# Value copies on VectorE, query and key parts on GpSimd, in a one-core attention and expert kernel

### Which function is being tuned?

```python
scale = 1.0 / np.sqrt(hd)                      # 0.25
for i in range(H):
    q_rot = _apply_rotary(q[:, i], cos, sin)
    k_rot = _apply_rotary(k[:, i], cos, sin)
    att = jnp.einsum('btd,bsd->bts', q_rot, k_rot) * scale
    if cascade_bias is not None:
        att = att + cascade_w[i - 1] * cascade_bias
    att = jnp.where(causal, -jnp.inf, att)
    att = jax.nn.softmax(att, axis=-1)
    head_outputs.append(jnp.einsum('bts,bsd->btd', att, v[:, i]))
    cascade_bias = jnp.mean(att, axis=1, keepdims=True)
out = jnp.concatenate(head_outputs, axis=-1) @ Wproj
...
x = _layernorm(x + attention(x)); x = _layernorm(x + experts(x))
```

### Which lines change?

The copy of the values (`v_move`) goes from ScalarE to VectorE. For the 112 chunks of queries and keys after the first 16, `qk_less` and `qk_second` go from VectorE to GpSimd, where `qk_first` and `qk_third` already were, and `qk_first` there becomes a copy. The queries are no longer multiplied by 0.25: the factor stands in the two operations that read the scores, and the rows of ones in the stacks become rows of fours.

```diff
-    TWO_ONES = float(np.array([0x3f803f80], np.uint32).view(np.float32)[0])
+    TWO_FOURS = float(np.array([0x40804080], np.uint32).view(np.float32)[0])
...
-        qk_first=("POOL", 1.49), qk_less=("DVE", 0.76), qk_second=("DVE", 0.48), qk_third=("POOL", 1.13),
+        qk_first=("POOL", 1.25), qk_less=("POOL", 1.25), qk_second=("POOL", 1.25), qk_third=("POOL", 1.13),
...
-        v_move=("ACT", 0.49),
+        v_move=("DVE", 0.6),
...
-    FIRST_SIDE = dict(qk_sin=("POOL", 2.8), qk_first=("ACT", 0.5), qk_second=("ACT", 0.5), qk_third=("DVE", 0.61))
+    FIRST_SIDE = dict(qk_less=("DVE", 0.6), qk_sin=("POOL", 2.8), qk_first=("ACT", 0.5), qk_second=("ACT", 0.5), qk_third=("DVE", 0.61))
...
-                engine.activation(att_t[:, ring:ring + end - base], scores[:, base:end], EXP,
+                engine.activation(att_t[:, ring:ring + end - base], scores[:, base:end], EXP, scale=SCALE,
                                   accum_out=col_sum[:, n, j:j + 1]).then_inc(s_exp_b, 1)
...
-                        engine.activation(parts[:, n % NPARTS, 0, :], rotated[:, n % 2, :], COPY,
-                                          scale=SCALE if n // 2 % 2 == 0 else 1.0).then_inc(s["qk_first"], 1)
+                        engine.copy(parts[:, n % NPARTS, 0, :], rotated[:, n % 2, :]).then_inc(s["qk_first"], 1)
...
-                engine.memset(rows, TWO_ONES).then_inc(s_set_up, 1)
+                engine.memset(rows, TWO_FOURS).then_inc(s_set_up, 1)
...
-                    op0=ALU.add, op1=ALU.min, scale=-1.0, scalar=least if low else BIG, accum_out=least).then_inc(s_max, 1)
+                    op0=ALU.add, op1=ALU.min, scale=-SCALE, scalar=least if low else BIG, accum_out=least).then_inc(s_max, 1)
...
+                    elif kind == "v_move":
+                        m, quad = n // 2, n % 2
+                        r, slot = m // SLOTS, m % SLOTS
+                        dve.wait_ge(s["v_b"], nth["v_b", n])
+                        if r >= 2:
+                            dve.wait_ge(s_pv, ((r - 1) * SPAN - SLOTS + slot + 1) * TB)
+                        engine.tensor_copy(v_sb[:, r % 2, slot, quad * WB:(quad + 1) * WB], room).then_inc(s["v_move"], 1)
...
-                        engine.scalar_tensor_tensor(
-                            out=resid[:, b, :], in0=rotated[:, b, :], scalar=SCALE if n // 2 % 2 == 0 else 1.0,
-                            in1=parts[:, n % NPARTS, 0, :], op0=ALU.mult, op1=ALU.subtract).then_inc(s["qk_less"], 1)
+                        engine.tensor_tensor(resid[:, b, :], rotated[:, b, :], parts[:, n % NPARTS, 0, :],
+                                             ALU.subtract).then_inc(s["qk_less"], 1)
...
-                        engine.tensor_scalar(parts[:, n % NPARTS, 0, :], rotated[:, n % 2, :], SCALE if n // 2 % 2 == 0 else 1.0,
-                                             None, ALU.mult).then_inc(s["qk_first"], 1)
+                        engine.tensor_copy(parts[:, n % NPARTS, 0, :], rotated[:, n % 2, :]).then_inc(s["qk_first"], 1)
+                    elif kind == "qk_less":
+                        pool.wait_ge(s["qk_first"], nth["qk_first", n])
+                        pool.wait_ge(s["qk_third"], nth["qk_third", n - 2])
+                        engine.tensor_tensor(resid[:, n % 2, :], rotated[:, n % 2, :], parts[:, n % NPARTS, 0, :],
+                                             ALU.subtract).then_inc(s["qk_less"], 1)
+                    elif kind == "qk_second":
+                        pool.wait_ge(s["qk_less"], nth["qk_less", n])
+                        engine.tensor_copy(parts[:, n % NPARTS, 1, :], resid[:, n % 2, :]).then_inc(s["qk_second"], 1)
```

More of the change, by code:

```diff
@@ L89, in block_kernel @@
     NEG = 4
-    TWO_ONES = float(np.array([0x3f803f80], np.uint32).view(np.float32)[0])
+    TWO_FOURS = float(np.array([0x40804080], np.uint32).view(np.float32)[0])
+    assert SCALE * 4.0 == 1.0
     SWAP = [i ^ 1 for i in range(32)]
@@ L339, in block_kernel @@
         cascade=("DVE", 0.2), qk_a=("PE", 0.92), qk_b=("PE", 0.96), qk_turn=("DVE", 1.24), qk_cross=("POOL", 1.36), qk_sin=("POOL", 1.25),
-        qk_first=("POOL", 1.49), qk_less=("DVE", 0.76), qk_second=("DVE", 0.48), qk_third=("POOL", 1.13),
+        qk_first=("POOL", 1.25), qk_less=("POOL", 1.25), qk_second=("POOL", 1.25), qk_third=("POOL", 1.13),
         w_mean=("PE", 0.4), w_center=("DVE", 0.2), w_fold=("PE", 0.5), w_folded=("DVE", 0.2),
-        g_x=("PE", 0.95), g_turn=("DVE", 0.34), g_keep=("DVE", 0.12), v_a=("PE", 0.95), v_b=("PE", 1.0), v_move=("ACT", 0.49),
+        g_x=("PE", 0.95), g_turn=("DVE", 0.34), g_keep=("DVE", 0.12), v_a=("PE", 0.95), v_b=("PE", 1.0), v_move=("DVE", 0.6),
         f_pa=("PE", 0.96), f_pb=("PE", 0.96), f_add=("DVE", 0.61), f_stat=("DVE", 0.67), f_aggr=("DVE", 0.72),
@@ L1464, in scalar_program @@
                         load_x(act, engine, n)
[L1465 to L1471, removed]
                     elif kind == "f_chance":
@@ L1615, in vector_program @@
                                              ALU.subtract).then_inc(s["qk_third"], 1)
[L1616 to L1619, removed]
                     elif kind == "f_add":
```

### What did one profiled run look like?

The page is one execution under the profiler, slowest core; times in us unless marked ns, Lnnn a source line. Parts: engine busy times, 40 slices in busy tenths (PEclk is TensorE's granted clock), DMA queues, the critical chain, the costliest instruction groups (busy, mean ns, idle before and its releaser), DMA issues.

```text
span 3252.7 us, 93639 instructions
## 1 busy us (share of the span) xinstructions
PE 2918.5 (90%) x29668; PEld 1632.7 (50%) x29668; DVE 2689.2 (83%) x9877; ACT 3024.1 (93%) x8685; POOL 2003.8 (62%) x5210
## 2 busy tenths in 40 slices
PE   6799999999999989999999999899999999899874
PEld 3344444444555445555555545455555555455653
DVE  7677777777898888889889798888988988888854
ACT  4799999999999999999999999999999999999444
POOL 5567676776564566666656466666645645456376
PEclk9899999999999999999999999999999999999888
DMA  5333434333344334433553533344454443245654
GB/s 168 119 98 102 121 93 129 93 110 96 114 130 118 108 88 137 136 111 103 159 150 94 141 106 112 88 145 138 123 140 124 113 113 100 59 129 163 199 182 160
DMA packets 273807, 399.34 MB, mean 123 GB/s; under 512 B 57509, under 2 KB 173229, under 8 KB 273312
## 3 DMA queue, kind: packets, MB, share of 16 engines
q1 hardware_dynamic: 258064, 354.96, 37.2%
q0 software_dynamic: 14976, 37.34, 3.9%
q10 hardware_dynamic: 272, 1.05, 0.1%
HBM read 289.38 MB, written 104.40 MB: 121 GB/s over the span
## 4 chain that ended last, share of the span: by engine, by line
PE 33%; ACT 28%; issue 13%; DVE 12%; POOL 8%; DMA 3%; SPq 3%; ACTq 0%; POOLq 0%; DVEq 0%
ACT att_t L1445 14%; ACT att_a L1435 13%; PE scores L1253 8%; PE pv L1271 6%; DVE att_a L1562 5%; PE scores L1240 3%; PE side L1240 3%; PE side L1303 2%; PE scores L1255 2%; SPq L2065 1%; PE scores L1405 1%; PE scores L1303 1%; PE side L1318 1%; PE side L1405 1%; PE side L1330 1%
## 5 line engine op out<-in xcount | busy, mean ns | idle before, releaser
L1435 ACT ACTIVATE att_a<-att_a,neg_max 128x128 f32<-128x128 f32 (+7 forms) x2048 | 1820.7, 891 | 16.5 <-DVE neg_max L1562 16.0
L1445 ACT ACTIVATE att_t<-scores 128x1024 f32<-128x1024 f32 (+7 forms) x2048 | 1560.4, 762 | 30.9 <-PE scores L1255 29.4
L1253 PE MATMUL scores<-q_stack,k_stack 102*128 102x512 bf16 (+3 forms) x3072 | 837.5, 330 | 119.5 <-ACT att_t L1445 101.7
L1271 PE MATMUL pv<-att_t,v_sb 128*32 128x256 f32 (+7 forms) x16384 | 719.2, 293 | 8.8 <-DVE o_sb L1593 6.5
L1562 DVE CUSTOM_DVE_ANT_0 att_a<-scores,window 128x512 f32<-128x512 f32 (+3 forms) x1058 | 604.1, 582 | 142.6 <-ACT att_a L1435 74.5
L1562 DVE CUSTOM_DVE_ANT_0 att_a<-side,window 128x512 f32<-128x512 f32 (+3 forms) x990 | 574.0, 590 | 142.5 <-ACT att_a L1435 73.9
L1445 ACT ACTIVATION_READ_ACCUMULATOR att_t<-scores 128x1 f32 x2048 | 658.4, 322 | 0.0
L1435 ACT ACTIVATION_READ_ACCUMULATOR att_a<-att_a,neg_max 128x1 f32 x2048 | 647.5, 316 | 0.0
L1271 PEld LDWEIGHTS pv<-att_t,v_sb 128*32 128x32 f32 x16384 | 428.8, 109 | 361.0 <-issue 203.0
L1240 PE MATMUL scores<-k_stack,q_stack 99*128 99x512 bf16 (+3 forms) x1569 | 485.7, 330 | 28.9 <-DVE neg_max L1562 12.3
L1253 PEld LDWEIGHTS scores<-q_stack,k_stack 102*128 102x128 bf16 x3072 | 255.5, 97 | 501.7 <-ACT att_t L1445 320.0
(11 more groups left out here) (340 smaller groups left out, 4787.3 us busy)
## 6 DMA issues: line engine op xcount, KB each, us to landing
runner_r<-in_experts SPq DMA_DIRECT2D x137, 384.0 KB
of_proj<-in_xt SPq DMA_DIRECT2D x49, 1024.0 KB
qk_parts<-of_proj SPq DMA_DIRECT2D x128, 384.0 KB, 2.8
q_stack<-qk_parts SPq DMA_DIRECT2D x256, 96.0 KB
k_stack<-qk_parts SPq DMA_DIRECT2D x256, 96.0 KB
q_stack<-qk_parts SPq DMA_DIRECT2D x256, 64.0 KB
k_stack<-qk_parts SPq DMA_DIRECT2D x256, 64.0 KB
head_out<-o_sb SPq DMA_DIRECT2D x252, 64.0 KB
```

The costliest lines, as they stand in the source:

```text
L1253: engine.matmul(scores[:, c0:c1], ks[0:ROWS_B, j * P:(j + 1) * P], qs[0:ROWS_B, j * P + c0 - base:j * P + c1 - base], start=True, stop=True)
L1271: made = engine.matmul(pv[32 * c:32 * c + 32, 0:2 * P].rearrange("p (n r) -> p n r", r=STRIP)[:, j:TB, :], lhsT, w[:, 0:TB - j, c * STRIP: ...
L1435: engine.activation(taken, taken, EXP, scale=-1.0, bias=neg_max[:, n, i:i + 1], accum_out=row_sum[:, n, i:i + 1]).then_inc(s_exp_a, 1)
L1445: engine.activation(att_t[:, ring:ring + end - base], scores[:, base:end], EXP, accum_out=col_sum[:, n, j:j + 1]).then_inc(s_exp_b, 1)
```

### How long did it take before?

| what | value |
|---|---|
| median of 3 runs | 3245.33 us (3242.83 to 3251.55) |
| the profiled execution, its own time | 3254.45 us |
| its span in the profile | 3252.7 us |
| PE (TensorE matmuls) busy | 2918.5 us, 90% |
| DVE (VectorE) busy | 2689.2 us, 83% |
| ACT (ScalarE) busy | 3024.1 us, 93% |
| POOL (GpSimd) busy | 2003.8 us, 62% |
| ACT busy, 160 to 240 us | 80.00 of 80 us |
| ACT busy, 2800 to 3000 us | 199.28 of 200 us |
| ACT busy, 3000 to 3080 us | 38.07 of 80 us |
| largest shares of the chain of waits | PE 33%, ACT 28%, issue 13%, DVE 12%, POOL 8% |

### Faster or slower?

Run time stayed within half a per cent, down by 0.39%.

The changed kernel took 3235.03 us (median of 10 runs, 3232.43 to 3242.37) where the kernel before took 3247.85 us (10 runs, 3242.83 to 3251.55): a ratio of 0.9961, with a 95% interval of 0.9954 to 0.9969. It is faster by 12.8 us, where 30 us were forecast, and the time lies inside the stated range of 3195 to 3252 us. The profiled execution's own time is 3236.69 us; the one of before took 3254.45 us, more than any of its ten runs, so the two traces lie further apart than the medians.

A forecast was written before the change was run, and what follows sets the result against it. ScalarE was taken to bound the attention. From 3245 us, 37 us came off for the value copies leaving it and 7 us were added for GpSimd's long instructions and TensorE's closeness: 3215 us, range 3195 to 3252 us.

The forecast's parts named there:

- ScalarE bounds the attention: In the attention, ScalarE sets the time: busy 398.89 of 400 us from 400 to 800 us, against TensorE's 368.32.
- a copy is worth about its own duration, 37 us in all: On ScalarE, removing 64 value copies (42.8 us) saves their durations; 56/64 counts, as eight come before ScalarE is full: 37 us.
- seven us come off for TensorE's closeness and for GpSimd: In the attention, GpSimd's long instructions delaying logarithm and bias steps, and TensorE's closeness, cost 7 us of the gain.
- VectorE ends near 100 us lighter, which may shorten a few waits: VectorE gains 44 us of value copies, gives up 61 us of bf16 copies and 86 us of subtractions.
- GpSimd gets 246 us more and its long steps may come late: GpSimd takes two steps for 112 chunks, 246 us more, about 84% busy where dense; it has room but may delay column scores.
- the strongest way to a slower kernel: In the dense stretch, late `log` and `biased` steps add about 1 us wait in some 60 units: 3265 us; slower given 0.14.
- start and tail stay: Before and behind the attention, the time does not change.

### Why the time fell by 13 us and not by 30

**The main cause.** 54 of the 64 value copies left ScalarE in the stretch in which it has hardly any free time (52 us idle of 2936). They had taken 25.9 us of it, and about half of that became time: the attention ended 12.1 us earlier and the kernel took 12.8 us less, 3235.0 instead of 3247.9 us. With the order of every engine kept, and only ScalarE's copies cut from 512 to 8 columns, the kernel was 10.4 us faster than before; with the parts on GpSimd and the values left on ScalarE it was as before (ratio 1.0001, 0.9992 to 1.0010).

**The forecast: ScalarE bounds the attention.** Right. VectorE was relieved of 87 us there in the run with the parts moved alone, and the time did not move.

**The forecast: a copy is worth about its own duration, 37 us in all.** This is the step that failed, by its size; the second is the 7 us taken off for waits. In the attention ScalarE's busy time fell by 25.1 us, its idle time rose by 11.4 us and the start came 1.5 us later: 12 us, where 37 less 7 were forecast. ScalarE's instructions overlap in the record: a copy of 0.68 us began 0.20 us before its predecessor's end, and its successor began 0.46 us after the copy did. The sum should have used the distance between starts, 0.48 us a copy: 26 us. The Trainium skill, page "ScalarE: Activation LUTs", section "What ACT_TABLE_LOAD costs", says that back-to-back activations overlap by about 93 ns; the trace agrees that they overlap, and shows 0.20 us from the copy's start to the end of the accumulator's read before it.

**The forecast: seven us come off for TensorE's closeness and for GpSimd.** Too little: it was 11.4 us of new idle time. With the short copies in the unchanged order, ScalarE was busy 20.0 us less in the attention and the attention got 13.2 us shorter, so 6.8 us came back as idle time; ScalarE's waits for TensorE rose from 20.5 to 26.3 us and from 24 places to 46. TensorE, busy 93% of that stretch, stands close behind. With the values alone on VectorE nothing came back (52.0 us idle beside 52.2), in an attention that held 13.7 us less of TensorE's work; this fits, but two things differ there. In the changed kernel ScalarE's wait for VectorE rose as well, from 7.2 to 14.5 us. That wait stayed at 13.2 us when the copies on VectorE were cut to 159 ns, so the copies' length doesn't make it. Which other work in the new order does is open: it wasn't tried. A small part may be TensorE's granted clock, which goes between two levels, 1.2 and 2.4 GHz, and is given here as the mean share of the upper one: from 400 to 800 us it was 0.98 in the changed kernel's trace, where it was 1.00 before. Of 21 runs of the kernel before, the two at a share of 0.974 took 3254.6 and 3257.9 us and the two at 0.980 took 3245.4 and 3249.4 us. The ten runs of the changed kernel had 0.976 in the mean and those 21 had 0.9775, which makes some 2 us, an estimate from these runs.

**The forecast: VectorE ends near 100 us lighter, which may shorten a few waits.** The relief shortened nothing by itself. When the values alone went to VectorE, the attention ended 30 us earlier, but ten more expert tiles (62 gathers instead of 52) had found no place in it and came behind, where they made the tail 21.6 us longer: total ratio 0.9988 (0.9979 to 0.9997), and in a second order 1.0005. How much of the 30 us is owed to this work having left the attention is not shown. With the move of the parts to GpSimd added, 51 gathers lie in the tail: the attention is 18 us longer than with the values alone and the tail 27 us shorter, so the move of the parts, worth nothing by itself, adds some 9 us to the copies. Why the timetable then keeps those tiles inside the attention is not shown. It may be the room on VectorE; but the parts' move also changed GpSimd's entries in the table, and an attention without the copies on ScalarE offers less time for side work whatever VectorE carries. The two orders with the values alone, 60 and 62 gathers in the tail, speak against chance.

**The forecast: GpSimd gets 246 us more and its long steps may come late.** By durations GpSimd's steps for the parts took 99 us more (four steps, 399.0 us, instead of two, 299.7 us), and GpSimd's busy time rose by 47, as its other instructions took less. The copies were priced at 1.2 us and took 0.62, so the second part added half of what was forecast, and the first part fell by 0.9 us, from 1.51 to 0.62, where 0.3 was forecast. Nothing was late: ScalarE waited 0.9 us for GpSimd's words, and the strongest way to a slower kernel, new waits of a microsecond in each dense unit, did not happen. VectorE ended 51 us lighter instead of 100. By durations the moved instructions do make nearly 100, so the others took more of its time; two groups of them grew by some 13 us, and the rest is open.

**The forecast: start and tail stay.** Nearly: the first column exponential starts 1.5 us later, and the tail is 5.7 us shorter in these two traces, with one gather less in it. The kernel before and the one that differs from it only by short copies on ScalarE have the same work in the tail, and their tails differ by 2.6 us, so little can be read from this.

### What carries over to other kernels?

Price an instruction that leaves a full engine by the distance between the starts around it, not by its duration, and expect only part of it where the next engine is nearly as full: here 13.2 of 20.0 us arrived beside a TensorE that was busy 93%. Where a timetable fills gaps with side work, look at how much of that work moved behind the main loop before a half change is called worthless: the half that frees the bottleneck and the half that moves other work can each measure as almost nothing (ratios of 0.9988 and 1.0001 here) and still be worth 0.9961 together.

### What did the hardware show?

GpSimd's time for one shape depends much on the operation: on 128x512, f32 in and bf16 out, the multiplication by a constant took 1514 ns, a subtraction of two inputs 1166 ns and a plain copy 618 ns. VectorE took 543 ns for such a copy.

A small instruction of VectorE can last until one of GpSimd ends. VectorE's `TENSOR_SCALAR` of two columns has a median of 169 ns, and its longest was 639 ns before and 1759 ns after. VectorE's timeline of the changed kernel there, then GpSimd's:

```profile
2204.32 1.76 DVE L1518 TENSOR_SCALAR runner_r<-runner_r 128x2 f32<-128x2 f32 x1
2206.00 0.15 DVE L1519 TENSOR_SCALAR runner_r<-runner_r 128x2 f32<-128x2 f32 x1
```

```profile
2203.79 1.06 POOL L2021 DMA_INDIRECT runner_r<-x_rows,in_id  x1 [0.17 <-issue]
2204.88 1.17 POOL L1986 TENSOR_TENSOR of_proj<-of_proj 128x512 f32<-128x512 f32 x1
```

The two-column instruction starts while GpSimd's gather runs (to 2204.85 us) and ends at 2206.08 us, 0.03 us after GpSimd's subtraction (2204.88 + 1.17 = 2206.05). The Trainium skill, page "SBUF — State Buffer", section "Who interferes with whom", says that VectorE, in its modes with two ports, and GpSimd share a pair of ports, and that the one that issues first holds it for the whole instruction while the other is blocked; the trace agrees with the blocking, but not plainly with the order, as the subtraction starts 0.56 us after VectorE's instruction and still ends first; no run here shows which mode the instruction was in. Over the run the mean of this group of 60 rose from 189 to 293 ns, and that of the 96 normalising instructions of 256 columns on the tiles from 447 to 518 ns: some 13 us of VectorE's time (60 x 0.10 + 96 x 0.07). GpSimd's load alone does not do it: with the parts moved and the values left on ScalarE the two means were 214 and 444 ns. What the 13 us cost was not measured.
